# Five graph layers: where the source weights, the gathered rows and the row numbers come from

### Which function is being tuned?

```python
def _L0_gnn_ref(x, ...):        # attention over the edges, 8 heads; not touched by the change
def _L1_gnn_ref(input_feature, edge_index, edge_attr, W, b, root, We, be, gamma, beta):
    row, col = (edge_index[0], edge_index[1])
    n = input_feature.shape[0]
    deg = jnp.zeros((n,), input_feature.dtype).at[row].add(1.0) + 1.0
    dinv = deg ** (-0.5)
    norm = (dinv[row] * dinv[col])[:, None]
    h = input_feature
    for l in range(L):                                  # L = 5
        xl = h @ W[l] + b[l]
        ee = edge_attr @ We[l] + be[l]
        msg = norm * jax.nn.relu(xl[row] + ee)
        agg = jnp.zeros_like(xl).at[col].add(msg)
        conv = agg + jax.nn.relu(xl + root[l]) / deg[:, None]
        mean = conv.mean(axis=0)
        var = conv.var(axis=0)
        hbn = (conv - mean) * jax.lax.rsqrt(var + BN_EPS) * gamma[l] + beta[l]
        if l < L - 1:
            hbn = jax.nn.relu(hbn)
        h = hbn + h
    return h
...
x = x + _L0_gnn_ref(_layernorm(x), ..., edge_attr_3, edge_index)
x = x + _L0_ffn_ref(_layernorm(x)[None], ...)[0]        # 8 experts, the two best
x = x + _L1_gnn_ref(_layernorm(x), edge_index, edge_attr_128, ...)
x = x + _L1_ffn_ref(_layernorm(x)[None], ...)[0]        # 8 experts, the best one
return x
```

### What does the change do?

The first layer still gathers rows of 258 numbers, and VectorE copies their two weights into two tables that stay on chip. The four later layers gather rows of 256 numbers (1024 bytes) from a second DRAM table and make their one-hots from the tables on chip; in them VectorE makes the even one-hot ahead of the message, and GpSimd waits for the message alone. The row numbers of a half turn are copied on chip by VectorE instead of loaded by SyncE, in all layers. The diff, without some declarations:

```diff
...
         self.ew_parts = sb("ew_parts", [EA, D], BF16)
         self.deg = sb("deg", [NT, P])
         self.rel_row = dr("rel_row", [1, EP], BF16)
+        self.pos_w, self.neg_w = sb("pos_w", [P, ET]), sb("neg_w", [P, ET])
+        self.xl_rows = dr("xl_rows", [NP, D])
         self.src_all = sb("src_all", [P, ET + BODY], I32)
         self.alpha_d = dr("alpha_d", [EP, HEADS])
         self.attn_d = dr("attn_d", [EP, HEADS])
...

     a, g = k.a, k.gl
     for q in range(2):
-        sp.dma_start(g.idx[:, q, :], a["src_halves"][q]).then_inc(g.idx_in[q], 16)
         sp.dma_start(g.ea[:, q, :], a["ea128"][:, q * HALF * P:(q + 1) * HALF * P]).then_inc(g.ea_in[q], 16)
+
+
+def number_half(k, it, q):
+
+
+    nc, g = k.nc, k.gl
+    nc.vector.tensor_copy(g.idx[:, q, :], k.src_all[:, bass.ds(it * BODY + q * HALF, HALF)]).then_inc(g.numbered, 1)


 def graph_first_inputs(k):
...
                 dve.wait_ge(g.xl_ready, t + 1)
                 v.tensor_tensor(row[:, i % 2, t % STEP, :], xl[t % 4][:, 0:D], g.rowb[:], ALU.add).then_inc(g.biased, 1)

+            for q in range(2):
+                number_half(k, 0, q)
             v.memset(k.h[:, :, NP:ACC], 0.0).then_inc(blank, 1)
             v.memset(k.dinv_row[:, NP:ACC], 0.0).then_inc(blank, 1)
             dve.wait_ge(root, 1)
...
     START_AT = BODY - LAG
     ep, ps, rp = g.banks[0:EB], g.banks[EB:EB + SB // 2], g.banks[EB + SB // 2]
     start = g.start
+    opening = tag == "first"
+    table = k.xl_table if opening else k.xl_rows
+    width = XROW if opening else D
     block = g.open()

     @block.sync
     def _(sp):
         def places(q, it):
-            cols = bass.ds(it * (BODY * P) + q * HALF * P, HALF * P)
-            return a["src_halves"][bass.ds(it * 2 + q, 1)].rearrange("a p j -> (a p) j"), a["ea128"][:, cols]
-
-        def load_rows(q, of_idx):
-            sp.dma_start(g.idx[:, q, :], of_idx).then_inc(g.idx_in[q], 16)
+            return a["ea128"][:, bass.ds(it * (BODY * P) + q * HALF * P, HALF * P)]

         def load_features(q, of_ea):
             sp.dma_start(g.ea[:, q, :], of_ea).then_inc(g.ea_in[q], 16)
...
             sp.sem_clear(s)
         with sp.Fori(0, ITERS - 1) as it:
             at = [places(q, it + 1) for q in range(2)]
-            landed = sp.snap(it * 16 + l * (16 * ITERS) + 16)
             used = [sp.snap(it * (BODY // 2) + HALF // 2 * (q + 1)) for q in range(2)]
             for q in range(2):
-
-                for j in range(q * HALF, q * HALF + HALF):
-                    sp.wait_ge(g.src_in[j], landed)
-                load_rows(q, at[q][0])
                 sp.wait_ge(g.product, used[q])
-                load_features(q, at[q][1])
+                load_features(q, at[q])

     @block.gpsimd
     def _(pool):
...
             for j in (2 * u, 2 * u + 1):
                 q = j // HALF
                 nc.gpsimd.indirect_dma_start(
-                    out=g.g[:, j, :], out_offset=None, in_=k.xl_table[:, :],
+                    out=g.g[:, j, 0:width], out_offset=None, in_=table[:, :],
                     in_offset=bass.IndirectOffsetOnAxis(ap=g.idx[:, q, j % HALF:j % HALF + 1], axis=0)
                 ).then_inc(g.src_in[j], 16)

         for u in range(BODY // 2):
             if u % (HALF // 2) == 0:
-                pool.wait_ge(g.idx_in[u // (HALF // 2)], l * (16 * ITERS) + 16)
+                pool.wait_ge(g.numbered, l * (2 * ITERS) + u // (HALF // 2) + 1)
                 pool.sem_inc(g.begun, 1)
             gather(u)
         with pool.Fori(1, ITERS) as it:
             for u in range(BODY // 2):
                 if u % (HALF // 2) == 0:
-                    pool.wait_ge(g.idx_in[u // (HALF // 2)], it * 16 + l * (16 * ITERS) + 16)
+                    pool.wait_ge(g.numbered, it * 2 + l * (2 * ITERS) + u // (HALF // 2) + 1)

                 pool.wait_ge(g.raw, it * (BODY // 2) - BODY // 2 + u + 1 + EB)
-                pool.wait_ge(g.hot, it * (BODY // 2) - BODY // 2 + u + 1)
-                pool.wait_ge(g.act_hot, it * (BODY // 2) - BODY // 2 + u + 1 + 2)
+                if opening:
+                    pool.wait_ge(g.hot, it * (BODY // 2) - BODY // 2 + u + 1)
+                    pool.wait_ge(g.act_hot, it * (BODY // 2) - BODY // 2 + u + 1 + 2)
+                    if u % (HALF // 2) == 0:
+                        pool.wait_ge(g.kept, it * 2 - 1 + u // (HALF // 2))
                 pool.sem_inc(g.begun, 1)
                 gather(u)

...
         def hot_tile(it, j, seen):

             n = it * (BODY // 2) + j // 2
-            act.wait_ge(g.src_in[j], seen)
+            if opening:
+                act.wait_ge(g.src_in[j], seen)
             act.wait_ge(g.summed, it * BODY + j + 1)
             act.wait_ge(g.act_hot, n + 1)
             nc.scalar.activation(g.away[:, j // 2 % 2, :], k.iota_row[:], ACT.Abs, bias=k.dst_rel[:, bass.ds(it * BODY + j, 1)],
                                  scale=-1.0).then_inc(g.distance, 1)
             act.wait_ge(g.distance, n + 1)
-            nc.scalar.activation(g.onehot[:, j, :], g.away[:, j // 2 % 2, :], ACT.Relu, bias=g.g[:, j, D:D + 1],
-                                 scale=g.g[:, j, D + 1:XROW]).then_inc(g.act_hot, 1)
+            at = bass.ds(it * BODY + j, 1)
+            bias, scale = (g.g[:, j, D:D + 1], g.g[:, j, D + 1:XROW]) if opening else (k.pos_w[:, at], k.neg_w[:, at])
+            nc.scalar.activation(g.onehot[:, j, :], g.away[:, j // 2 % 2, :], ACT.Relu, bias=bias, scale=scale
+                                 ).then_inc(g.act_hot, 1)

         with act.Fori(0, ITERS) as it:
             seen = it * 16 + l * (16 * ITERS) + 16
...
                                     ).then_inc(g.raw, 1)

         def hot_tile(it, j):
-            nc.vector.tensor_scalar(g.onehot[:, j, :], k.iota_row[:], k.dst_rel[:, bass.ds(it * BODY + j, 1)],
-                                    g.g[:, j, D:D + 1], ALU.is_equal, ALU.mult).then_inc(g.hot, 1)
+            at = bass.ds(it * BODY + j, 1)
+            weight = g.g[:, j, D:D + 1] if opening else k.pos_w[:, at]
+            nc.vector.tensor_scalar(g.onehot[:, j, :], k.iota_row[:], k.dst_rel[:, at], weight, ALU.is_equal, ALU.mult
+                                    ).then_inc(g.hot, 1)
+
+        def keep_half(it, q):
+
+            tiles, at = slice(q * HALF, (q + 1) * HALF), bass.ds(it * BODY + q * HALF, HALF)
+            nc.vector.tensor_copy(k.pos_w[:, at], g.g[:, tiles, D])
+            nc.vector.tensor_copy(k.neg_w[:, at], g.g[:, tiles, D + 1]).then_inc(g.kept, 1)

         def add_sums(n, u, i, base):

...
         def body(it, first):
             seen = it * 16 + l * (16 * ITERS) + 16
             for u in range(BODY // 2):
+                if not opening:
+                    dve.wait_ge(g.summed, it * BODY + 2 * u + 2)
+                    hot_tile(it, 2 * u)
                 add_pair(it, u, seen)
+                if u % (HALF // 2) == HALF // 2 - 1:
+                    number_half(k, it + 1, u // (HALF // 2))
+                    if opening:
+                        keep_half(it, u // (HALF // 2))
                 if u == 0:
                     bases = lagging_bases(k, dve, base_regs, it * BODY)
                 for i in range(2):
                     if 2 * u >= LAG or not first:
                         add_sums(it * BODY + 2 * u - LAG, u - LAG // 2, i, bases[2 * u + i])
-                    if i == 0:
+                    if i == 0 and opening:

                         hot_tile(it, 2 * u)
                     if u == BODY // 2 - 2 + i and i == 0:
...
         load_first_half_tiles(k, sp)
         for i in range(NSTEP):
             sp.wait_ge(g.biased, STEP * (i + 1))
-            sp.dma_start(tile_rows(k.xl_table, i * STEP, STEP, 0, D), row[:, i % 2, :, :]).then_inc(g.stored[i % 2], 16)
+            sp.dma_start(tile_rows(k.xl_rows, i * STEP, STEP), row[:, i % 2, :, :]).then_inc(g.stored[i % 2], 16)
         for i in range(2):
             sp.wait_ge(g.stored[i], 16 * ((NSTEP + 1 - i) // 2))

...
-        self.idx_in = [sem(f"idx_in{i}") for i in range(2)]
+        self.numbered = sem("numbered")
...
-        "src_halves": src.reshape(ET // HALF, HALF, P).transpose(0, 2, 1),
```

More of the change, by code:

```diff
@@ L2323, in __init__ @@
         (self.xlt_ready, self.rooted, self.started, self.begun, self.raw, self.product, self.hot, self.relu, self.summed,
-         self.added, self.act_hot, self.distance) = edges = [sem(n) for n in (
+         self.added, self.act_hot, self.distance, self.kept) = edges = [sem(n) for n in (
              "xlt_ready", "rooted", "started", "begun", "raw", "product", "hot", "relu", "summed",
-             "added", "act_hot", "distance")]
+             "added", "act_hot", "distance", "kept")]
         self.of_nodes, self.of_edges = nodes + self.stored, edges
```

### What does the profiler show before the change?

How to read it: one execution, slowest core, us unless ns; L and a number is a source line. 1 busy time by engine, 2 the same in 40 slices (tenths; PEclk the granted TensorE clock), 3 DMA queues, 4 the chain that set the end, 5 groups by cost and what they waited for, 6 DMA issues and landing times. The chain is left out here.

```text
span 6209.1 us, 96475 instructions
## 1 busy us (share of the span) xinstructions
PE 4352.1 (70%) x21956; PEld 3596.6 (58%) x21957; DVE 2983.5 (48%) x7137; ACT 2169.1 (35%) x4764; POOL 2946.6 (47%) x3174
## 2 busy tenths in 40 slices
PE   5666662877997677766777666766667766667678
PEld 3444442766886566655666555655556655666555
DVE  4434347664223445454444544445445454455644
ACT  2111113641222344433444344433344433444311
POOL 3444442843332555535555355553555535555233
PEclk8777776988998888888888788887888888888789
DMA  5454453854665444434444343433334434444332
GB/s 185 146 155 154 148 158 95 222 146 130 183 183 146 114 112 118 121 93 119 112 116 117 94 119 111 114 110 96 112 112 116 119 99 120 112 115 121 108 101 92
DMA packets 429338, 782.78 MB, mean 126 GB/s; under 512 B 212572, under 2 KB 269520, under 8 KB 412007
## 3 DMA queue, kind: packets, MB, share of 16 engines
q0 software_dynamic: 136704, 360.53, 21.2%
q1 hardware_dynamic: 281489, 402.18, 21.0%
q10 hardware_dynamic: 11094, 19.50, 1.0%
HBM read 669.16 MB, written 114.48 MB: 126 GB/s over the span
## 5 line engine op out<-in xcount | busy, mean ns | idle before, releaser
L1954 POOL DMA_INDIRECT g_g<-xl_table,g_idx x2080 | 1970.3, 947 | 1616.1 <-issue 1096.2
L1998 PE MATMUL g_b<-g_onehot,g_msg 128*128 128x128 f32 x8320 | 1384.9, 320 | 911.6 <-ACT g_msg L2057 402.8
L1998 PEld LDWEIGHTS g_b<-g_onehot,g_msg 128*128 128x128 f32 x8320 | 1303.6, 230 | 1133.6 <-DVE agg L2086 878.4
L2086 DVE TENSOR_TENSOR agg<-agg,g_b 128x256 f32 x2080 | 867.7, 417 | 1308.3 <-remote 803.0
L1985 PE MATMUL g_b<-g_we,g_ea 128*128 128x256 f32 x4160 | 1305.7, 444 | 186.3 <-DVE g_msg L2073 130.4
L2057 ACT ACTIVATE g_msg<-g_msg 128x512 f32<-128x512 f32 x1040 | 650.8, 626 | 1162.7 <-DVE g_msg L2073 1050.6
L1985 PEld LDWEIGHTS g_b<-g_we,g_ea 128*128 128x128 f32 x4160 | 851.0, 227 | 309.8 <-DVE g_msg L2073 158.4
L2073 DVE TENSOR_TENSOR g_msg<-g_g,g_b 128x512 f32<-128x512 f32 x1040 | 710.4, 683 | 547.9 <-remote 301.2
L538 PE MATMUL sc_pe_h<-ae_h_rows,sc_onehot 128*128 x1664 | 509.1, 457 | 305.9 <-DVE sc_prod L643 240.4
L506 POOL DMA_INDIRECT sc_g<-h_table,sc_idx x416 | 397.2, 955 | 474.6 <-DVE sc_alpha L635 353.1
L538 PEld LDWEIGHTS sc_pe_h<-ae_h_rows,sc_onehot 128*128 128x128 f32 x1664 | 349.3, 221 | 421.0 <-issue 361.0
(11 more groups left out here) (306 smaller groups left out, 3699.0 us busy)
## 6 DMA issues: line engine op xcount, KB each, us to landing
g_ea<-in_ea SPq DMA_DIRECT2D x260, 512.0 KB
ex_w<-in_f_w SPq DMA_DIRECT2D x80, 1024.0 KB
e_rows<-sc_g SPq DMA_DIRECT2D x52, 1088.0 KB
at_g<-e_rows SPq DMA_DIRECT2D x104, 544.0 KB, 4.6
g_g<-xl_table,g_idx POOLq DMA_INDIRECT x2080
xl_table<-g_rows SPq DMA_DIRECT2D x25, 640.0 KB, 3.8
sc_rel<-rel_row ACTq DMA_DIRECT2D x52, 256.0 KB
sc_g<-h_table,sc_idx POOLq DMA_INDIRECT x416
```

The costliest lines, as they stand in the source:

```text
L1954: nc.gpsimd.indirect_dma_start(out=g.g[:, j, :], out_offset=None, in_=k.xl_table[:, :], in_offset=bass.IndirectOffsetOnAxis(ap=g.idx[:, q, ...
L1998: last = nc.tensor.matmul(ps[u % (SB // 2)][:, at:at + P], g.msg[:, j, b * P:(b + 1) * P], g.onehot[:, j, :], start=True, stop=True)
L2086: nc.vector.tensor_tensor(window, window, ps[u % (SB // 2)][:, i * D:(i + 1) * D] .rearrange("p (b n) -> p b n", b=K), ALU.add).then_inc(g ...
```

### How long did it take before?

| what | before |
|---|---|
| median of 3 runs | 6203.15 us (6199.98 to 6211.71) |
| profiled execution, its own time | 6210.88 us |
| profiled execution, its span | 6209.1 us |
| TensorE busy (matmul) | 4352.1 us, 70% |
| VectorE busy | 2983.5 us, 48% |
| GpSimd busy | 2946.6 us, 47% |
| ScalarE busy | 2169.1 us, 35% |
| granted TensorE clock, mean | 0.829 |
| gathers of the graph layers | 2080, 1970.3 us on GpSimd |
| software_dynamic queue (gathers), bytes | 360.53 MB |

### What was predicted before the run?

The prediction took the round between VectorE, ScalarE and TensorE, with its "remote" pauses, to set the turn. It summed 6203 - 90 (one-hot) + 40 (row-number copies) + 10 (first-layer copies) to about 6163 us, range 6060 to 6260.

### What happened to the run time?

The edit cost 3.3% of the run time.

The changed kernel takes 6418.12 us, the median of 8 runs (6404.4 to 6428.77); the kernel before takes 6209.24 us in the same comparison. The ratio is 1.0331, with a 95% interval of 1.0313 to 1.0348: slower by 3.3%, outside the predicted range.

What follows compares the result with a forecast made beforehand.

Steps and rivals of the forecast that it cites:

- the two bursts of eight: Gathers after messages 3 and 7: about 10 us a burst, rows needed half a turn later, so 0 us.
- The one-hot ahead of the message: Four later layers: even one-hot ready before VectorE's pause, saving TensorE's wait, 115 us over 104 turns, counted as 90 us.
- The copies on VectorE: Two copies of 128x8 row numbers every turn, with address work: 0.3 us a turn, 40 us lost over 130 turns.
- The first layer, whose copies of the weights: Four small copies a turn in the first layer, adding up to 10 us.
- The shorter row: Gathered rows in the later layers: said to lie off the path, 0 us.
- The forecast for a slower kernel, 6281 us: VectorE leaves pauses no earlier; copies and longer instruction stream cost 0.6 us in each of 130 turns; slower given 0.32.

### Why was the prediction wrong?

The main cause of the loss: VectorE copies the row numbers of half a turn only after messages 3 and 7 of the eight in a turn (counted from 0), so GpSimd stands still for 4.7 to 4.9 us in the window read (975.1 us in all over the four later layers), then issues eight gathers without a gap, and VectorE's pause in the meantime does not end before that burst does. Half a turn is eight tiles of 128 edges, or four pairs; message 3 is that of the fourth pair, and a pause is a stretch of several us in which VectorE waits, put down by the profile to "remote". The copies put alone into the kernel before take it to 6407.94 us, 3.1% slower, against 3.3% for the whole change. With the copies kept and each gather made to wait for a message three pairs later, the changed kernel takes 6116.69 us, 301 us less; how much of that this delay would also win in the kernel before was not tried.

**The step that failed.** The prediction said of the two bursts of eight: a burst takes about 10 us, its rows are needed half a turn later, so it costs 0 us. The length was right (9.7 us), and in the window read no message waits for a gathered row. But it asked only when the rows are needed. VectorE's pause ended 1.97 us after the last gather of a burst, the next copy stood behind that pause, and the next burst behind the copy: 14.5 us around, twice a turn. Leaving four of 16 gathers out took about 5.6 to 6.1 us from a turn. In the kernel before, a pause stopped the gathers as well, since the one-hot that they waited for stood behind the same pause; that brake kept the bursts shorter, at a median of six against eight (gathers less than 0.35 us apart in front of each pause over 2.5 us, in the four later layers). The length of a burst alone does not order the runs, though: with the numbers loaded by SyncE it was also eight and a turn took 27.4 to 27.5 us, and with one copy for each pair it was six and a turn took 27.9 to 28.4 us. The late start of the next burst goes with the loss better: in the changed kernel the next gather began a median of 2.8 us after the end of a pause, in the kernel before and with SyncE's numbers 1.5 us.

**The one-hot ahead of the message, forecast to win 90 us.** The prediction took TensorE's wait for VectorE's one-hot as time that would be saved. That wait did vanish, 11.6 us in 300 before and none after. It was not won: TensorE waits for the message instead, 83.7 us in the same 300. With the numbers loaded by SyncE as before, and all else of the change kept, the kernel took 6264.88 us against 6208.28 before it, 0.9% slower. A wait that another wait behind it can take over was booked as time.

**The copies on VectorE, forecast to cost 0.3 us a turn.** As work that was not too low: each is 0.17 us, and eight a turn in place of SyncE's loads cost 0.7 us a turn, so two cost at most about 0.2 us a turn, some 23 us over 130 turns (an estimate, as the eight also change when the gathers go).

**The first layer, whose copies of the weights were forecast to cost 10 us.** With the numbers loaded by SyncE and the rest of the change kept it took 28.5 us a turn against 27.2 before, 34 us over 26 turns. Its gathers wait there for the copies of the weights too, which again stand after messages 3 and 7; whether this wait is the reason was not tried alone.

**The shorter row, forecast at 0 us.** Rows of 64 bytes in place of 1024 left the pause behind the burst (1.79 us after the last gather) and took some 0.6 us from a turn, so eight bytes less of 1032 can hardly matter.

**The forecast for a slower kernel, 6281 us.** It rested on the work of the copies and on the longer instruction stream, and missed both the size and the mechanism.

### What carries over to other kernels?

Before a wait on an engine that fetches ahead is dropped or moved, look at what it does as a brake: here gathers issued far ahead of their use still set when VectorE's pause ended. Ask where the new release stands in the program, and if it stands behind a pause that the released work prolongs, expect a ring. Pacing by the work itself gave the most here: gathers that wait for a message three pairs later, 6116.69 us, against 6355.58 us with a copy for each pair. A new copy of 0.17 us is cheap, its place is not.

### What did the runs show of the hardware?

The pauses are not of VectorE alone. In the changed kernel they come together, and TensorE stops inside one block of eight matmuls that wait for nothing:

```profile
3303.03 0.61 PE L2005 MATMUL g_b<-g_onehot,g_msg 128*128 128x128 f32 x4
3304.71 0.27 PE L2005 MATMUL g_b<-g_onehot,g_msg 128*128 128x128 f32 x1 [1.07 <-issue]
...
3305.44 0.58 PE L2005 MATMUL g_b<-g_onehot,g_msg 128*128 128x128 f32 x3 [0.46 <-issue]
3305.69 0.98 DVE L2104 TENSOR_TENSOR agg<-agg,g_b 128x256 f32 x2 [4.56 <-remote]
...
3305.85 0.62 ACT L2063 ACTIVATE g_start<-g_b,g_rootb 128x128 f32<-128x128 f32 x2 [3.13 <-remote]
```

The block begins at 3303.03, has holes of 1.07 and 0.46 us put down to "issue", and goes on at 3305.44; VectorE and ScalarE leave pauses of 4.56 and 3.13 us put down to "remote" at 3305.69 and 3305.85. The burst's last gather was over at 3303.71.

The semaphore events in the trace tell what VectorE waits for: signals of TensorE. Between 3320.01 and 3320.31 five of them arrive, for five blocks of matmuls whose records ended between 3312.90 and 3317.03, and the add behind the pause waits for the first, so that signal came 7.1 us after the record's end. VectorE's and ScalarE's own signals in that time, at 3314.96 and 3316.54, came within 0.1 us of their instructions' ends. Of the 195 pauses over 2.5 us in the four later layers of the changed kernel, 168 end with five such signals within 0.7 us. Whether the signals are held up or the matmuls themselves end later than their records, whose ends are modelled, is not shown.

In the changed kernel the pauses of VectorE fall on the same places of its program in most turns: between message 2 and the add behind it in 91 of the 104 turns of the later layers, between message 6 and its add in 87 (messages counted from 0). In the kernel before, the first stood mostly one pair later, after message 3. The places are not bound to VectorE's instructions, though: where GpSimd alone was changed, to wait for a message three pairs later, VectorE's pauses stood in front of message 4 in 94 turns and of message 7 in 60.

Why TensorE's signals come late was not shown. The Trainium skill, Runtime: NRT & Kernel Launch, section on instruction fetch mechanics, says that an engine's instructions come in blocks of 16 KiB by a DMA queue of its own, and that the cost of crossing a block is mostly hidden. This case's trace does not show the pauses to be such loads. The page of the changed kernel has 51 packets of instructions over the whole execution (packets, MB, share of 16 engines):

```profile
q8 instruction: 20, 0.33, 0.0%
q14 instruction: 31, 0.25, 0.0%
```

From 2900 to 6000 us, where the pauses stand in every turn, it has none, only these:

```profile
q0 software_dynamic: 77021, 210.40, 23.5%
q1 hardware_dynamic: 40800, 116.69, 12.8%
```

Whether the trace records the loads of every engine is not known. The gathers' bytes are not what holds the pauses up, since with 21.55 MB or 1.24 MB in a window the pause ended 1.97 or 1.79 us behind the last gather; whether it is their descriptors, their packets or GpSimd's work in making them stays open, and so does why the pause ends 1.5 us behind the last gather in some kernels and 2.0 us in others.
